# A fused S4D, attention and 8-bit feed-forward block: the closing order of batches 13, 14 and 15 is rewritten, with three buffers for the turned 8-bit rows and filler matmuls on TensorE

## The chip, the cores and the metric

The kernel runs on one core of one Trainium2 chip. The metric is the device time of one execution in microseconds. Three runs of the kernel before gave 977.02 (median), 975.55 and 977.4. One further execution was profiled; it took 977.71.

## The reference, cut to what matters

Sixteen sequences ("batches" here, 0 to 15) of 128 rows by 1024 columns go through three layers. The change touches the last two only.

```python
h = _L0_tok_ref(...)                      # S4D kernel, float32
h = h + attention(_layernorm(h))          # 32 heads of 32 columns, causal softmax, then @ wo.T
h = h + ffn(_layernorm(h))

def ffn(x):                               # one row at a time
    amax = max(abs(x)); iscale = amax / 127.0
    q = clip(round(x / max(iscale, 1e-12)), -127, 127).astype(int8)
    return matmul(q, qweight_t) * iscale * wscale + bias
```

## The kernel before, in words

For each batch the second half of the program does: queries and keys (products with `wq`, `wk`, each float32 operand split into a high and a low fp16 part, so three matmuls for one), rotation on VectorE, scores, softmax, weighing of the values, the output product with `wo`, residual sum and layer norm, 8-bit rounding, the 8-bit product with `wf`, and the sum that goes to the output. Thirty-two heads are worked in eight waves of four heads. All engines run an order written out by hand, each in its own block (`block.sync`, `block.gpsimd`, `block.vector`, `block.scalar`, `block.tensor`), tied together by semaphores. For batches 1 to 14 a loop interleaves the stages of neighbouring batches; the closing section behind it, for batch 15 (`LAST`) and what is left of 13 and 14, is a list of single calls, and it is this list that the change rewrites.

One wave w of batch b passes through these steps: `maxima` (VectorE, lines 1275 to 1279: mask, maximum, bias), `probabilities` (ScalarE: four exponentials at line 1462, the high part at 1466), `probabilities_low` (GpSimd, line 1131), `probabilities_turned` (a DMA transpose on SP's queue, line 991), `weigh` (TensorE, twelve short matmuls at lines 1594 to 1596) and `normalise` (VectorE, lines 1287 and 1289). `weigh` of wave w first waits for the transpose of wave w and for the `normalise` of wave w-2, since two PSUM banks alternate. After waves 0 to 3, and again after waves 4 to 7, a half of the attention output is split (`outputs_high` on ScalarE, line 1471; `outputs_low` on GpSimd, line 1131) and turned (`outputs_turned`, line 999). `projected(b, hf, ks)` is the output product for the column half hf; with `first` (ks 0 to 3) it needs the first turned half and with `second` the other one. Each such call has 12 matmuls of 512 columns (line 282).

Behind it on VectorE: `residual(b, hf)` (line 1219, then half statistics at 214, and on the second half an aggregate at 218), the inverse root on GpSimd (`inverse_root`, lines 243 and 246), `residual_normed` (222), `row_largest` (1236), `quantise` (1240 to 1250; for batch 15 in two halves, 1246 and 1247), the DMA transpose of the 8-bit rows (`quantised_turned`, 1006; `last_quantised_turned`, 1012), `ffn` on TensorE (line 1605, eight matmuls of 512 columns per half) and `ffn_out` on VectorE (1300 and 1305). `store` and `last_stored` (948, 1017) send the result out. GpSimd's `add_bias` (1126) runs after `residual_normed`.

The closing order before, by engine. TensorE: `scores(15, 0)`, `keys`, waves 5 to 7 of batch 14, both `projected(14, hf, first)`, `scores(15, 1)`, waves 0 and 1 of batch 15, `projected(14, 0, second)`, wave 2, `projected(14, 1, second)`, waves 3 to 6, `projected(15, 0, first)`, wave 7, both `ffn(13, hf)`, the other three `projected(15, ...)`, both `ffn(14, hf)`, then `ffn(15, ...)` in two parts. VectorE: `maxima` of wave 7, `quantise(13)`, `residual(14, 0)`, `normalise` of wave 4, `residual(14, 1)`, `normalise` of waves 5 to 7, `ffn_out(13, ...)`, `residual_normed(14)`, `quantise(14)`, both `residual(15, hf)`, `ffn_out(14, 1)`, `residual_normed(15)`, `quantise(15)`, `ffn_out(14, 0)`, `ffn_out(15, ...)`. SP: transposes of waves 6 and 7, `quantised_turned(13)`, `outputs_turned(15, 1)`, `store(13)`, `quantised_turned(14)`, the two last transposes, `store(14)`, the two last stores.

All 8-bit rows are turned into the one buffer `q8t`, so a transpose waits for the 8-bit product of the batch before (`f_full`). Batch 13's 8-bit product is scaled by `quant[:, 1:2]`, which `quantise(14)` overwrites; batch 14 has a copy of its own, `last_scale_of_ffn`.

## Time and profile before

| what | value |
|---|---|
| median of three runs | 977.02 us (975.55 to 977.4) |
| the profiled execution | 977.71 us, its span 975.7 us |
| TensorE matmuls busy | 889.5 us, 91% of the span |
| VectorE, ScalarE, GpSimd busy | 726.2, 492.7, 485.1 us |
| mean granted TensorE clock | 0.965 of full |

The profile counts time from the start of the span. "Granted clock" 1.00 is 2.4 GHz and 0.50 is 1.2 GHz. Matmul durations overlap (their pipeline is modelled), so the time of a row of matmuls is read from the start of the first to the end of the last, as the merged rows have it. In a timeline the number in brackets is how long the engine sat idle before the row, and what ended the wait. The part that the change touches begins at about 905 us.

### The profile page before, as it was taken

The numbers are of one execution on the slowest core, as the hardware profiler recorded it, in microseconds if no ns is written. First come the engines' busy times: TensorE is split into PE (matmuls) and PEld (weight loads), VectorE is DVE, ScalarE is ACT, GpSimd is POOL, SyncE is SP. The second block draws the span as 40 slices with busy tenths as digits, with TensorE's granted clock in tenths as the row PEclk, the third lists the DMA queues.
The fourth block names the chain that finished last, engine by engine and source line by source line (L and its number), as shares of the span: only waits on it lengthen the run. The fifth ranks groups of instructions, "written<-read, shape, count | busy, mean of one in ns | idle before, by whom it ended". The sixth has DMA issues, their size and how long they took to land.

```text
span 975.7 us, 18995 instructions
## 1 busy us (share of the span) xinstructions
PE 889.5 (91%) x6976; PEld 456.4 (47%) x6976; DVE 726.2 (74%) x1398; ACT 492.7 (51%) x1053; POOL 485.1 (50%) x531
## 2 busy tenths in 40 slices
PE   1668999999989896999999999999999999999864
PEld 0254555466534453445444444454445444544431
DVE  7999879976431656777787787777876877778775
ACT  6874438556312565455455455554554555545520
POOL 3172336476534344465455564654545546545641
PEclk9788999999989997999999999999999999999978
DMA  9944675666665977978888987878899889887952
GB/s 337 389 141 119 193 209 154 191 197 185 198 164 159 196 139 174 177 154 163 162 132 163 164 158 153 156 158 166 128 173 158 157 153 158 155 169 134 172 114 65
DMA packets 370939, 165.50 MB, mean 170 GB/s; under 512 B 324640, under 2 KB 353056, under 8 KB 370848
## 3 DMA queue, kind: packets, MB, share of 16 engines
q1 hardware_dynamic: 370848, 164.30, 77.2%
q8 instruction: 55, 0.90, 0.4%
q14 instruction: 36, 0.29, 0.1%
HBM read 50.87 MB, written 33.69 MB: 87 GB/s over the span
## 4 chain that ended last, share of the span: by engine, by line
PE 50%; DVE 9%; DMA 4%; ACT 3%; POOL 3%; issue 2%; SPq 1%; ACTq 0%; DVEq 0%
PE pj L282 40%; PE pj L1605 4%; PE sc L1584 2%; DVE negmax L1277 2%; DVE sc L1275 1%; DMA xt<-x_dram 1%; ACT pr L1462 1%; PE ops L282 1%; PE ops L1594 1%; POOL wt L1131 1%; PE ops L1596 1%; PE ops L1595 1%; DMA xs<-x_dram 1%; POOL qs L1131 1%; DVE quant L1236 1%
## 5 line engine op out<-in xcount | busy, mean ns | idle before, releaser
L282 PE MATMUL pj<-wt,xt 128*128 128x512 f16 x1440 | 328.1, 384 | 14.2 <-DMA xt<-xs 10.6
L1131 POOL TENSOR_TENSOR wt<-pr,wt 128x512 f16<-128x512 f32 x128 | 152.6, 1193 | 211.8 <-ACT wt L1466 211.8
L1462 ACT ACTIVATE pr<-sc,negmax 128x128 f32<-128x128 f32 x512 | 146.2, 368 | 218.0 <-DVE negmax L1279 217.7
L282 PEld LDWEIGHTS pj<-wt,xt 128*128 128x128 f16 x1440 | 139.0, 99 | 178.1 <-issue 18.1
L282 PE MATMUL pj<-wt,xs 128*128 128x512 f16 x768 | 174.9, 381 | 3.3 <-DVE qr L1257 2.0
L282 PE MATMUL pj<-wt,ot 128*128 128x512 f16 x768 | 175.7, 383 | 0.1
L1131 POOL TENSOR_TENSOR qs<-qr,qs 128x512 f16<-128x512 f32 x64 | 88.5, 1382 | 73.9 <-ACT qs L1455 69.3
L282 PEld LDWEIGHTS pj<-wt,xs 128*128 128x128 f16 x768 | 72.6, 98 | 87.4 <-issue 3.6
L282 PEld LDWEIGHTS pj<-wt,ot 128*128 128x128 f16 x768 | 73.1, 98 | 85.4 <-issue 3.5
L1275 DVE TENSOR_TENSOR sc<-sc,cst 128x512 f32<-128x512 f32 x128 | 87.9, 687 | 7.0 <-PE sc L1584 6.6
L1277 DVE TENSOR_REDUCE negmax<-sc 128x4 f32<-128x512 f32 x128 | 88.5, 691 | 4.4
L1255 DVE SCALAR_TENSOR_TENSOR qr<-pj,coef,sinp 128x256 f32<-128x256 f32 x64 | 30.8, 480 | 76.5 <-ACT sinp L1443 40.4
L1466 ACT ACTIVATE wt<-pr 128x512 f16<-128x512 f32 x128 | 80.7, 630 | 4.0
L243 POOL TENSOR_TENSOR st<-st,cst 128x1 f32<-128x1 f32 x128 | 37.9, 296 | 69.2 <-DVE st L218 61.6
L497 POOL TENSOR_TENSOR wt<-wt 128x1024 f16<-128x1024 f32 x24 | 54.5, 2284 | 35.2 <-ACT wt L741 35.2
L1605 PE MATMUL pj<-wf,q8t 128*128 128x512 bf16 x240 | 58.4, 389 | 6.2 <-DMA q8t<-wt 6.2
L1594 PE MATMUL ops<-vh,wt 128*128 128x33 f16 x512 | 52.3, 179 | 11.1 <-DVE o L1289 7.6
L262 POOL TENSOR_TENSOR xs<-kl,xs 128x1024 f16<-128x1024 f32 x15 | 43.6, 2905 | 34.6 <-ACT xs L257 34.6
L834 PE MATMUL ps_k<-wf,fa 128*128 128x128 f32 x256 | 53.2, 291 | 8.0 <-DVE wt L520 7.9
L275 DVE SCALAR_TENSOR_TENSOR vl<-pj,vh 128x512 f16<-128x512 f32 x30 | 20.6, 687 | 48.8 <-ACT vh L268 48.6
L1594 PEld LDWEIGHTS ops<-vh,wt 128*128 128x128 f16 x512 | 43.2, 96 | 25.6 <-DMA wt<-wt 7.6
L834 PE MATMUL ps_k<-wf,wt 128*128 128x128 f32 x256 | 52.2, 287 | 0.0
(174 smaller groups left out, 1355.0 us busy)
## 6 DMA issues: line engine op xcount, KB each, us to landing
kl<-k_dram SPq DMA_DIRECT2D x22, 512.0 KB, 4.5
k_dram<-kst SPq DMA_DIRECT2D x32, 256.0 KB, 2.9
x_dram<-xs SPq DMA_DIRECT2D x15, 512.0 KB, 3.0
vh_dram<-vh SPq DMA_DIRECT2D x16, 264.0 KB, 2.7
vh<-vh_dram SPq DMA_DIRECT2D x32, 132.0 KB, 2.6
wt<-in_L_attn_wv SPq DMA_DIRECT2D x8, 512.0 KB, 7.0
wt<-in_L_attn_wk SPq DMA_DIRECT2D x8, 512.0 KB, 16.0
wt<-in_L_attn_wq SPq DMA_DIRECT2D x8, 512.0 KB, 9.6
```

The source lines that it names most:

```text
L243: pool.tensor_tensor(*step).then_inc(pch, 1)
L262: pool.tensor_tensor(both(halves, 1), split(rows_), both(halves, 0), ALU.subtract).then_inc(x_low, 1)
L282: last = pe.matmul(bank, a(k), wt[:, m, k, hf, part], start=(k, n) == (0, 0), stop=(k, n) == (NA - 1, 2))
L497: pool.tensor_tensor(dst[:, :, 1], staged(j).rearrange("p (f n) -> p f n", f=2), dst[:, :, 0], ALU.subtract).then_inc(tile_low, 1)
L834: last = pe.matmul(o, f[:, q % 2, h].rearrange("p c a -> p (c a)"), mags[:, q % 2, h].rearrange("p s t -> p (s t)"), start=f is fa, stop=f ...
L1131: pool.tensor_tensor(out_, full, high, ALU.subtract).then_inc(done, 1)
L1275: dve.tensor_tensor(s4, s4, mask.unsqueeze(1).to_broadcast([P, 4, P]), ALU.add).then_inc(masked, 1)
L1277: dve.tensor_reduce(negmax[:, w], s4, AX_X, ALU.max, negate=True).then_inc(max_found, 1)
L1462: last = act.activation(pr[:, g % 2, j], sc[:, w % 4, j], ACT.Exp, bias=negmax[:, w, j:j + 1])
L1466: act.activation(psp[:, g % 3, 0], pr[:, g % 2].rearrange("p j t -> p (j t)"), ACT.Copy).then_inc(ph_rdy, 1)
L1594: pe.matmul(oview[:, g % 2, at:at + HD + 1], pt[:, g % 3, 0, j], vh[:, h], start=True, stop=False)
L1605: last = pe.matmul(ffn_bank(b, hf), q8t[:, k], wf[:, k, hf * HALF:(hf + 1) * HALF], start=k == 0, stop=k == NA - 1)
```

## The change

The first output product no longer stands between waves 6 and 7: all eight waves of batch 15 are weighed first, then the four `projected(15, ...)` calls follow, then `ffn(13, ...)`, `ffn(14, ...)` and `ffn(15, ...)`. A new helper `keep_clock(bank, n)` issues n matmuls of 512 columns whose result nobody reads: six after wave 5, six after wave 6, eight and ten between the 8-bit product of batch 14 and that of batch 15. TensorE's wait for the exponentials of wave 5 stands ahead of wave 3 now. On VectorE `normalise(14, 5)` goes ahead of `keys_rotated(15, 1)`; both `residual(14, hf)` and waves 4 and 5 go ahead of `quantise(13)`; a copy of batch 13's scale is added; `ffn_out(13, ...)` moves from before `residual_normed(14)` to behind it, one half before `residual_normed(15)` and one after `quantise(15)`; both `ffn_out(14, ...)` go behind `quantise(15)`. Batches 13 and 14 get turned buffers of their own (in the space of `wk`, so their transposes wait for the last keys product instead of `f_full`), batch 15 keeps `q8t`, and the product of batch 13 is scaled into the space of `qs`. On SP `store(13)` goes behind the two last transposes. GpSimd's and ScalarE's orders stay.

```diff
@@ -118,6 +118,7 @@
         vl = sb("vl", [P, HEADS, HD], F16)
         pj = ctx.enter_context(nc.psum_tensor("pj", [P, 2, HALF], F32))
         AHEAD = 2
+        LAST_Q8 = NB - 2
         blocks = wt[:].rearrange("p m k f r n -> p (m k) (f r n)").bitcast(F32)
         mats = [wv, wk, wq, wo]
         w_in = [sem(f"w_in{j}") for j in range(4 * NA)]
@@ -856,10 +857,13 @@
         rden = sb("rden", [P, 2, 4])
         coef = sb("coef", [P, 5])
         quant = sb("quant", [P, 3])
-        last_scale_of_ffn = sb("last_scale_of_ffn", [P, 1])[:]
+        last_scales_of_ffn = sb("last_scales_of_ffn", [P, 2])
         pt = wt[:, V, 1:4].rearrange("p b f r n -> p b (f r n)")[:, :, 0:2 * 4 * P].rearrange("p b (r j t) -> p b r j t", r=2, t=P)
         psp = wt[:, V, 4:7].rearrange("p b f r n -> p b (f r n)")[:, :, 0:2 * 4 * P].rearrange("p b (r n) -> p b r n", r=2)
         last_ot = wt[:, V, 7].rearrange("p f r n -> p (f r n)").rearrange("p (f r k t) -> p f r k t", f=2, r=2, t=P)
+        last_products = qs[:].rearrange("p a r n -> p (a r n)").bitcast(F32)
+        last_q8t = {LAST_Q8 + n: wt[:, K, n].rearrange("p f r n -> p (f r n)").bitcast(BF16)[:, 0:L].rearrange("p (k t) -> p k t", t=P)
+                    for n in range(2)}
         last_rows_out = wt[:, Q, 0].rearrange("p f r n -> p (f r n)").bitcast(F32)
         q8 = wt[:, V, 0, 0].rearrange("p r n -> p (r n)").bitcast(BF16)
         sc = ctx.enter_context(nc.psum_tensor("sc", [P, 4, 4, P], F32))
@@ -894,6 +898,10 @@
         FFN_ORDER = [(0, 1)] * NB
         FFN_ORDER[LAST - 1] = (1, 0)
 
+        def turned_q8(b):
+
+            return last_q8t[b] if b >= LAST_Q8 else q8t[:]
+
         def stream(b):
 
             return last_rows_out if b == LAST else (hb, kl)[b % 2]
@@ -1002,14 +1010,16 @@
             def quantised_turned(b):
 
                 sp.wait_ge(q8_rdy, b + 1)
-                need(sp, f_full, 2 * b)
-                sp.dma_start_transpose(q8t[:], q8).then_inc(q8_turned, 16)
+                if b < LAST_Q8:
+                    need(sp, f_full, 2 * b)
+                else:
+                    sp.wait_ge(k_full3, 2 * NB)
+                sp.dma_start_transpose(turned_q8(b), q8).then_inc(q8_turned, 16)
 
             def last_quantised_turned(hf):
 
                 sp.wait_ge(last_q8[hf], 1)
-                sp.wait_ge(f_full, 2 * LAST)
-                sp.dma_start_transpose(q8t[:, 4 * hf:4 * hf + 4], hs_(q8, hf)).then_inc(last_q8_turned[hf], 16)
+                sp.dma_start_transpose(turned_q8(LAST)[:, 4 * hf:4 * hf + 4], hs_(q8, hf)).then_inc(last_q8_turned[hf], 16)
 
             def last_stored(hf):
 
@@ -1106,10 +1116,10 @@
                 probabilities_turned(LAST, w)
             quantised_turned(LAST - 2)
             outputs_turned(LAST, 1)
-            store(LAST - 2)
             quantised_turned(LAST - 1)
             for hf in range(2):
                 last_quantised_turned(hf)
+            store(LAST - 2)
             store(LAST - 1)
             for hf in range(2):
                 last_stored(hf)
@@ -1292,8 +1302,8 @@
             def ffn_out(b, hf):
 
                 place, n = FFN_ORDER[b].index(hf), 2 * b + FFN_ORDER[b].index(hf) + 1
-                product_ = qr[:, hf] if b == LAST - 1 else hs_(tmp, hf)
-                factor = last_scale_of_ffn if b == LAST - 1 else quant[:, 1:2]
+                product_ = {LAST - 2: hs_(last_products, hf), LAST - 1: qr[:, hf]}.get(b, hs_(tmp, hf))
+                factor = last_scales_of_ffn[:, b - LAST + 2:b - LAST + 3] if b in (LAST - 2, LAST - 1) else quant[:, 1:2]
                 if b == 0 and hf == 0:
                     dve.wait_ge(rows_in, 32)
                 dve.wait_ge(f_full, n)
@@ -1389,9 +1399,10 @@
             residual(LAST - 2, 1)
             for w in range(2):
                 maxima(LAST, w)
+            normalise(LAST - 1, 5)
             keys_rotated(LAST, 1)
             maxima(LAST, 2)
-            for w in range(5, WAVES):
+            for w in range(6, WAVES):
                 normalise(LAST - 1, w)
             maxima(LAST, 3)
             residual_normed(LAST - 2)
@@ -1404,27 +1415,30 @@
             for w in range(2, 4):
                 normalise(LAST, w)
             maxima(LAST, 7)
+            for hf in range(2):
+                residual(LAST - 1, hf)
+            for w in range(4, 6):
+                normalise(LAST, w)
             quantise(LAST - 2)
-            residual(LAST - 1, 0)
-            normalise(LAST, 4)
-            residual(LAST - 1, 1)
-            for w in range(5, WAVES):
+            dve.tensor_copy(last_scales_of_ffn[:, 0:1], quant[:, 1:2]).then_inc(ffn_scale_rdy, 1)
+            for w in range(6, WAVES):
                 normalise(LAST, w)
-            for hf in range(2):
-                ffn_out(LAST - 2, hf)
-            dve.wait_ge(out_rdy, LAST - 1)
+            dve.wait_ge(ffn_scale_rdy, 1)
             residual_normed(LAST - 1)
             row_largest(LAST - 1)
             quantise(LAST - 1)
-            dve.tensor_copy(last_scale_of_ffn, quant[:, 1:2]).then_inc(ffn_scale_rdy, 1)
+            dve.tensor_copy(last_scales_of_ffn[:, 1:2], quant[:, 1:2]).then_inc(ffn_scale_rdy, 1)
             for hf in range(2):
                 residual(LAST, hf)
-            dve.wait_ge(ffn_scale_rdy, 1)
-            ffn_out(LAST - 1, 1)
+            dve.wait_ge(ffn_scale_rdy, 2)
+            dve.wait_ge(k_turned, 16 * 2 * NB)
+            ffn_out(LAST - 2, 0)
             residual_normed(LAST)
             row_largest(LAST)
             quantise(LAST)
-            ffn_out(LAST - 1, 0)
+            ffn_out(LAST - 2, 1)
+            for hf in FFN_ORDER[LAST - 1]:
+                ffn_out(LAST - 1, hf)
             for hf in range(2):
                 ffn_out(LAST, hf)
 
@@ -1602,9 +1616,14 @@
                 if b == 0:
                     pe.wait_ge(w8_rdy, NA)
                 for k in ks:
-                    last = pe.matmul(ffn_bank(b, hf), q8t[:, k], wf[:, k, hf * HALF:(hf + 1) * HALF], start=k == 0, stop=k == NA - 1)
+                    last = pe.matmul(ffn_bank(b, hf), turned_q8(b)[:, k], wf[:, k, hf * HALF:(hf + 1) * HALF], start=k == 0, stop=k == NA - 1)
                 if NA - 1 in ks:
                     last.then_inc(f_full, 1)
+
+            def keep_clock(bank, n):
+
+                for _ in range(n):
+                    pe.matmul(bank, wt[:, K, 2, 0, 0, 0:P], wt[:, K, 2, 0, 0], start=True, stop=True)
 
             oview = ops[:].rearrange("p b k t -> p b (k t)")
 
@@ -1708,20 +1727,27 @@
             projected(LAST - 1, 0, second)
             weigh(LAST, 2)
             projected(LAST - 1, 1, second)
-            for w in range(3, 7):
+            pe.wait_ge(p_rdy, WAVES * LAST + 6)
+            for w in range(3, 6):
                 weigh(LAST, w)
-            pe.wait_ge(p_rdy, WAVES * LAST + 6)
-            projected(LAST, 0, first)
+            keep_clock(score_bank(0), 6)
+            weigh(LAST, 6)
+            keep_clock(score_bank(0), 6)
             weigh(LAST, 7)
-            for hf in range(2):
-                pe.wait_ge(op_taken, 2 * (LAST - 1) + hf + 1)
-                ffn(LAST - 2, hf)
-            projected(LAST, 1, first)
-            for hf in range(2):
-                projected(LAST, hf, second)
-            pe.wait_ge(p_rdy, WAVES * NB)
-            for hf in FFN_ORDER[LAST - 1]:
-                ffn(LAST - 1, hf)
+            for part in (first, second):
+                for hf in range(2):
+                    projected(LAST, hf, part)
+            for b in (LAST - 2, LAST - 1):
+                for hf in FFN_ORDER[b]:
+                    if b == LAST - 2:
+                        pe.wait_ge(op_taken, 2 * (LAST - 1) + hf + 1)
+                    else:
+                        pe.wait_ge(p_rdy, WAVES * NB)
+                    ffn(b, hf)
+            pe.wait_ge(o_normed, WAVES * NB)
+            keep_clock(oview[:, 0], 8)
+            pe.wait_ge(last_q8[0], 1)
+            keep_clock(oview[:, 0], 10)
             for part in range(2):
                 pe.wait_ge(last_q8_turned[part], 16)
                 for hf in range(2):
```

## Rows read from the trace of the kernel before

**Rows 1.** TensorE by stretch: us, matmul time (count), granted clock, DMA share, GB/s

```profile
915.04:918.45 3.41, 3.41 (x10) 0.50 0.89 167
918.45:932.10 13.65, 10.55 (x144) 1.00 0.85 154
932.10:942.34 10.24, 5.91 (x36) 0.50 0.66 102
942.34:962.82 20.48, 15.32 (x81) 1.00 0.20 51
962.82:969.64 6.82, 4.21 (x10) 0.50 0.39 115
```

**Rows 2.** timeline of TensorE: start, us, operation, [idle before <- releaser]

```profile
913.77 0.18 PE L1594 MATMUL ops<-vh,wt 128*128 128x33 f16 x1 [3.77 <-DVE o L1289]
...
914.08 7.03 PE L282 MATMUL pj<-wt,ot 128*128 128x512 f16 x24
...
936.95 0.19 PE L1594 MATMUL ops<-vh,wt 128*128 128x33 f16 x1 [3.80 <-DVE o L1289]
...
937.28 5.24 PE L282 MATMUL sc<-wt 128*128 128x512 f16 x12
...
946.12 7.93 PE L282 MATMUL sc<-wt 128*128 128x512 f16 x36
...
965.43 5.69 PE L1605 MATMUL pj<-wf,q8t 128*128 128x512 bf16 x16 [6.25 <-DMA q8t<-wt]
```

**Rows 3.** chain that ended last, 905 to 976 us: start, us, what

```profile
918.35 4.27 DMA ot<-osp
...
962.96 2.42 DMA q8t<-wt
```

**Rows 4.** timeline of VectorE up to the last wave

```profile
910.80 0.48 DVE L1255 SCALAR_TENSOR_TENSOR qr<-pj,coef,sinp 128x256 f32<-128x256 f32 x1 [0.93 <-ACT sinp L1443]
...
928.66 0.18 DVE L1287 RECIPROCAL rden<-ops 128x4 f32<-128x4 f32 x1 [0.34 <-PE ops L1596]
...
931.57 1.74 DVE L1249 TENSOR_SCALAR tmp<-tmp,quant 128x1024 f32<-128x1024 f32 x1
...
934.92 0.74 DVE L1219 SCALAR_TENSOR_TENSOR hb<-pj,coef,hb 128x512 f32<-128x512 f32 x1
...
936.31 0.17 DVE L1287 RECIPROCAL rden<-ops 128x4 f32<-128x4 f32 x1
...
942.85 0.18 DVE L1287 RECIPROCAL rden<-ops 128x4 f32<-128x4 f32 x1 [3.63 <-PE ops L1596]
```

**Rows 5.** timeline of VectorE behind the last wave

```profile
955.60 0.21 DVE L218 BATCH_NORM_AGGREGATE st<-st 128x2 f32<-128x12 f32 x1
...
957.57 0.75 DVE L1300 SCALAR_TENSOR_TENSOR qr<-sc,last_scale_of_ffn,wsc 128x512 f32<-128x512 f32 x1 [1.76 <-PE sc L1605]
...
958.96 0.81 DVE L222 TENSOR_SCALAR tmp<-wt,st 128x1024 f32<-128x1024 f32 x1
...
963.71 0.74 DVE L1300 SCALAR_TENSOR_TENSOR qr<-sc,last_scale_of_ffn,wsc 128x512 f32<-128x512 f32 x1
...
970.30 0.75 DVE L1300 SCALAR_TENSOR_TENSOR tmp<-pj,quant,wsc 128x512 f32<-128x512 f32 x1 [5.12 <-PE pj L1605]
...
972.47 0.69 DVE L1305 TENSOR_TENSOR wt<-wt,tmp 128x512 f32<-128x512 f32 x1
```

**Rows 6.** transposes issued at 907.7 and at 932.8 us, us from issue to landing

```profile
wt<-wt SPq DMA_TRANSPOSE x1, 4.7
...
wt<-wt SPq DMA_TRANSPOSE x1, 3.5
```

**Rows 7.** timeline of SP's queue

```profile
932.79 2.96 SPq L991 DMA_TRANSPOSE wt<-wt  x2
...
945.29 1.23 SPq L999 DMA_TRANSPOSE wt<-osp  x1
```

**Rows 8.** timeline of GpSimd: the last step of the last inverse root

```profile
957.87 0.19 POOL L246 TENSOR_TENSOR st<-st 128x1 f32<-128x1 f32 x1
```

## The prediction

> **What bounds the kernel now.** I read the windows of TensorE with its clock first, then the timelines of TensorE and VectorE, then the chain that ended last, and only from 905 us on, since the change touches nothing before. Up to there TensorE is busy without a break. Behind it the kernel alternates between waits and products that run slowly because of them. The windows [rows 1] show granted clocks of 0.50 in three stretches: 3.4 us behind the idle time that ended at 913.77, 10.2 us from 932.1 to 942.3, and 6.8 us from 962.8 to 969.6; elsewhere it is 1.00. In the timeline [rows 2] 12 output products at the low level take 5.24 us (0.437 each) and 36 at the high one 7.93 us (0.220 each), so a product at half clock costs 0.217 us more.
>
> Three waits set the end. First, wave 6 begins only at 936.95, idle 3.80 us before, released by VectorE [rows 2]: `normalise` of wave 4 stands behind `quantise(13)`, which takes from 931.57 to 934.9 for its two large steps alone, and behind `residual(14, 0)` [rows 4]. The first output product then runs 5.24 us at half clock between waves 6 and 7, so VectorE gets wave 7 at 942.85 after 3.63 us of nothing [rows 4]. Second, `ffn_out(14, 1)` starts at 957.57 and holds `residual_normed(15)` until 958.96 [rows 5], while the inverse root was ready at 958.06 [rows 8]. Third, the last 8-bit product starts at 965.43 behind 6.25 us of idle time, at the low clock [rows 1, 2].
>
> **Ahead of wave 4 nothing is won.** `normalise(14, 5)` fits into the 0.93 us in which VectorE waits at 910.80 [rows 4]. That frees wave 7 of batch 14, which today waits for it until 913.77 [rows 2]; next it is held by its own transpose, issued at 907.7 and landed 4.7 us later [rows 6], at 912.4. So the 24 products that start at 914.08 [rows 2] start at about 912.7, and at full clock take 5.2 us instead of 7.03: scores(15, 1) about 3 us earlier. But `projected(14, 0, second)` needs the turned second half of batch 14, a transpose issued at 918.35 and landed at 922.62 [rows 3]. Its makers (the rotation of the keys, GpSimd's low parts, SP's three transposes ahead of it) stay in order and time. TensorE had reached it at the same moment, so the 3 us become idle time there. Wave 3's `normalise` stays at 928.66 [rows 4], and with it ScalarE's `outputs_high(15, 0)`, the last two waves' exponentials and their transposes. The earlier wait for wave 5's exponentials is covered: their maxima come earlier than now; without this cover, waves 3 to 7 would queue behind it. Term: 0; as a gain at most 3 us, as a loss see the second rival.
>
> **Wave 7.** VectorE is through with the last maxima at 931.1, three tiny steps ahead of 931.57 [rows 4]. Two residuals follow, 1.4 us for the first (934.92 to 936.31 [rows 4]) and 1.6 with the aggregate, so `normalise` of wave 4 ends near 934.6 and no longer counts. Wave 6 is then held by its transpose: the pair is issued from 932.79 on, the second near 934.5 [rows 7], each landing 3.5 us later [rows 6], so 936.3 and 938.0. The idle time before wave 6 is still over 4 us (the fillers behind wave 5 end near 931.5), as long as those of 3.77 and 3.80 us that went with a drop [rows 1, 2]. So I take the low clock: six fillers at 0.437 = 2.6 us, wave 7 at 939.2 and its `normalise` done at 940.2, against 943.36 (0.5 us behind 942.85 [rows 4]). Term: -3.15. Bounds: with the clock kept, fillers of 1.3 us, wave 7 is held by its transpose, 938.0: -4.4.
>
> **Output products.** 48 of them from 939.5. TensorE is busy without a break from 936.3; rows 2 and 1 show the clock back 4.5 us after the start at 914.0, 5.1 after 937.3 and 4.2 after 965.4. I take 5.1, so 941.4: 4.4 products at 0.437, 19.6 at 0.22 to 945.7. The second turned half of batch 15 was issued at 945.29 [rows 7], with 3.15 taken off and 3.5 to land at 945.6, so it doesn't hold them. The other 24 end at 950.9, against 954.05 [rows 2]. The term stays at -3.15. Bounds: clock back at once, 950.4; 1.7 us later than assumed, 951.7.
>
> **The 8-bit work of 13 and 14.** `quantise(13)` now runs behind wave 5 and is over by 938; `residual_normed(14)`, `row_largest` and `quantise(14)` take VectorE to about 945.6, even if GpSimd's bias sum slows them as 931.57 is slowed [rows 4] (1.74 us; 3.4 for the pair). `residual(15, 0)` can't start before 948.3, so 2.7 us of cover remain; without it each microsecond would be one. The copy of a scale (one element per partition) is in that cover. The turned buffers cost nothing: they only take away waits for `f_full`. From the last output product to the end of the inverse root it is 4.0 us now (954.05 to 958.06 [rows 8]); `ffn_out(13, 0)` fits in that, its product being ready 1.8 us after 950.9. So `residual_normed(15)` starts at 954.95, where it was 958.96 [rows 5]: another -0.85, together -4.0.
>
> **The last product.** The first transposed half was issued at 962.96 and took 2.42 us [rows 3]: now 958.96 to 961.4. TensorE does 32 8-bit products from 950.9 (7.0 us, to 957.9) and 18 fillers (3.9 us), ending at 961.8: they hold the last product back by 0.4 us and keep its clock. Twelve products at 0.22 give the first half at 964.4, where `ffn_out(15, 0)` stood at 970.30 [rows 5]: -5.9. VectorE has meanwhile three `ffn_out` more than before ahead of it, less the one that stood there at 963.71 [rows 5]: three of 1.4 us each (970.30 to 973.16 is 2.86 for two [rows 5]) from 959.8 to 964.0, covered by 0.4 us. If TensorE were quicker, VectorE would be late next. `store(13)` and `store(14)` now leave near 961 and 964, the last two at 965.8 and 967.2. Before, `store(14)` was long gone. The DMA share was 0.20 to 0.39 here [rows 1], so I add 0.1 us, bounds 0 and 0.5.
>
> **Sum.** -3.15 - 0.85 - 1.9 (the last product) + 0.1 = -5.8. The profiled execution took 977.71 (2.0 around its span), 0.7 above the median of the runs. 977.71 - 5.8 = **971.9 us**; set against the median it would be 971.2.
>
> **Rivals.** *The new idle time costs the clock* (0.30). The 24 products end at 917.9; the scores and two waves take at most 1.5 us (today they lie between 921.1 and 922.62 [rows 2, 3]). From about 919.2 on TensorE waits, and behind it stand 24 products that now run at 1.00 [rows 1]. For it: 3.8 us idle took the clock at 915 [rows 1, 2]. Against it: the gap is 3.4, and if the clock already drops in the gap before (910 to 912.4), the slow products there are hidden, as today. Price: 3.4 us at half clock as at 915.04 [rows 1] cost 1.7 us; if it stays low for longer, 3. Wave 3 and all behind it move by that: -4.1 to -2.8, so 973.6 to 974.9. The Trainium skill's page "TensorE: Matmul & The Clock Gate", section "HAM oscillation — how this bites in real kernels", speaks against the change at this place: idle time between bursts makes the next burst start cold, every time anew. By that rule the result would be 973.6; the rows at 915 agree with it, though at a slightly longer gap.
>
> *The fillers do more than assumed* (0.07): the clock holds past 932, wave 7 at 938.0 and all 48 products at 0.22: they end at 948.9, and the whole is -7.5 us: 970.2.
>
> *The last fillers don't hold the clock* (0.10), because the wait for the transpose comes between them and the product: 12 products at 0.437 are 2.6 us more, so -3.2: 974.5.
>
> *Nothing comes of it* (0.05): if wave 7 were held by something that rows don't show (its values, its PSUM bank), TensorE would do the same work in the same span, and only the 0.85 us at 958 and the fillers' 2.2 remain as a possible gain, both eaten by the three sums that VectorE now does behind `quantise(15)` (4.2 us): 976 to 978.
>
> *Slower* (0.04): the clock falls ahead of 922.6 and stays low through both `projected(14, ..., second)` and the first 24 products of batch 15. 24 x 0.217 = 5.2 and another 19.6 x 0.217 = 4.3 us: +3.7, so 981.4. It decides from 27 products at the low clock on (27 x 0.217 = 5.8). Against it: no stretch of unbroken work shows the low clock for over 5.1 us.
>
> **Numbers.** The forecast itself has 0.44. Low end: the better rival 0.7 lower for the median, 969.4. High end: the costlier form of the clock rival, 974.9. Two in 10 stay outside. A measurement here can tell about 0.2%, 2 us: faster means under 975.07. The forecast and the first three rivals make 0.91; in 0.04 of it the dear form of the first and the third meet (-5.8 + 3 + 2.6, a change of 0.2 us), so faster is 0.87. Same is these 0.04 and 0.04 of the case in which nothing comes of it; slower is the last rival and the other 0.01.
>
> **What the new profile would show.** Wave 7's twelve short matmuls right behind six fillers near 939, and VectorE's idle time before that `normalise` gone down; no granted clock of 0.50 behind 945; `residual_normed(15)` directly behind the inverse root near 955; the last product starting near 961.8 and its 12 products in 2.6 us. It is wrong if `normalise` of wave 3 comes later than 928.7, if the 48 products start behind 940, or if VectorE is still in `ffn_out(14, 0)` when the last product is done.

## The result, and the profile after

The changed kernel took 970.15 us, the median of seven runs (967.72 to 973.32); the kernel before, on the same chips, 977.25 (975.04 to 978.52). The ratio of runs on the same chip is 0.9938, 95% interval 0.9919 to 0.9958: 6.1 us less, between 4.1 and 7.9. (The two medians themselves lie 7.1 us apart; the ratio is used here.) The forecast was 971.9, range 969.4 to 974.9. The profiled execution took 969.14, its span 967.3.

From the page of the changed kernel, its span, TensorE's line and the granted clock in 40 slices:

```profile
span 967.3 us, 19055 instructions
...
PE 889.6 (92%) x7006; PEld 456.1 (47%) x7006; DVE 725.3 (75%) x1399; ACT 492.6 (51%) x1053; POOL 485.3 (50%) x531
...
PEclk9888999999999997999999999999999999999899
```

TensorE is as busy as before (889.5 us then): the 30 filler matmuls add work, and matmuls that no longer run at half clock take it away.

The two spans can't be compared as they stand. The instructions up to the closing section are the same, but they took a different time. A mark that both kernels have is the aggregate of batch 13's statistics (VectorE, line 218, now 219). Before, and after with the rows that answer to [rows 4, 5]:

```profile
905.86 0.21 DVE L218 BATCH_NORM_AGGREGATE st<-st 128x2 f32<-128x12 f32 x1
```

```profile
903.91 0.21 DVE L219 BATCH_NORM_AGGREGATE st<-st 128x2 f32<-128x12 f32 x1
...
937.30 0.18 DVE L1297 RECIPROCAL rden<-ops 128x4 f32<-128x4 f32 x1 [1.09 <-PE ops L1610]
...
940.39 2.17 DVE L1259 TENSOR_SCALAR tmp<-tmp,quant 128x1024 f32<-128x1024 f32 x1
...
952.70 0.81 DVE L223 TENSOR_SCALAR tmp<-wt,st 128x1024 f32<-128x1024 f32 x1 [1.17 <-POOL st L247]
...
961.99 0.75 DVE L1310 SCALAR_TENSOR_TENSOR tmp<-pj,quant,wsc 128x512 f32<-128x512 f32 x1 [0.28 <-PE pj L1619]
```

The mark stands at 905.86 before and at 903.91 after: 1.95 us of the 8.4 us between the spans arose ahead of anything that was changed. From the mark to the end ("closing section" from here on) it was 69.84 us and is 63.39: **6.45 us less**. Across the 14 traces of this study the mark lay between 901.89 and 908.63, so all traces are read from their mark.

The timeline of TensorE after, as in [rows 2]:

```profile
911.28 0.21 PE L1608 MATMUL ops<-vh,wt 128*128 128x33 f16 x1 [3.24 <-DMA wt<-wt]
...
911.65 8.04 PE L283 MATMUL pj<-wt,ot 128*128 128x512 f16 x24
...
921.01 2.75 PE L283 MATMUL pj<-wt,ot 128*128 128x512 f16 x12
...
931.49 0.21 PE L1608 MATMUL ops<-vh,wt 128*128 128x33 f16 x1 [1.48 <-DMA wt<-wt]
...
931.85 2.60 PE L1626 MATMUL sc<-wt 128*128 128x512 f16 x6
...
935.20 0.19 PE L1608 MATMUL ops<-vh,wt 128*128 128x33 f16 x1 [0.74 <-DMA wt<-wt]
...
935.51 1.45 PE L1626 MATMUL sc<-wt 128*128 128x512 f16 x6
...
937.11 5.34 PE L283 MATMUL sc<-wt 128*128 128x512 f16 x24
942.83 5.35 PE L283 MATMUL sc<-wt 128*128 128x512 f16 x24 [0.38 <-DMA wt<-osp]
...
954.93 4.14 PE L1626 MATMUL ops<-wt 128*128 128x512 f16 x18
959.18 3.63 PE L1619 MATMUL pj<-wf,wt 128*128 128x512 bf16 x16
```

and single microseconds of TensorE after, in the columns of [rows 1]:

```profile
910.00:911.00 1.00, 0.00 (x0) 0.66 0.91 192
...
917.00:918.00 1.00, 1.00 (x5) 0.93 1.04 201
...
930.00:931.00 1.00, 0.01 (x1) 0.90 0.92 176
...
934.00:935.00 1.00, 0.45 (x2) 0.90 1.18 235
```

Four things stand in these rows. Wave 7 of batch 14 waited for its transpose until 911.28, the clock fell at 910.3, and the 24 products took 8.04 us. Behind them nothing waited: the second half of batch 14's output product began at once, 17.10 us behind the mark (16.81 before). Ahead of wave 6 the clock was low only from 930.8 to 934.2. The 48 output products took 11.07 us, 0.38 of it waiting for the turned second half. And the 18 fillers run from 954.93 straight into the last product at 959.18, whose 16 matmuls take 3.63 us instead of 5.69 [rows 2].

### The profile page after: what moved, and what is told of

The parts are those of the page before. It is cut to its first block, busy times and chain, and to the rows that moved or that the text cites. A ratio compares the mean times of both kernels' runs of the same rounds, so it can differ in the third digit from the quotient of the medians.

```text
span 967.3 us, 19055 instructions
## 1 busy us (share of the span) xinstructions
PE 889.6 (92%) x7006; PEld 456.1 (47%) x7006; DVE 725.3 (75%) x1399; ACT 492.6 (51%) x1053; POOL 485.3 (50%) x531
## 4 chain that ended last, share of the span: by engine, by line
PE 47%; DVE 10%; DMA 5%; POOL 3%; ACT 3%; issue 2%; SPq 2%; DVEq 0%; ACTq 0%
PE pj L283 37%; PE pj L1619 4%; DMA xs<-x_dram 2%; DVE negmax L1287 2%; DVE sc L1285 2%; PE sc L1598 2%; DMA wt<-wt 2%; ACT pr L1476 1%; PE ops L283 1%; POOL wt L1141 1%; PE ops L1608 1%; POOL hb L1136 1%; DVE hb L1315 1%; PE ops L1610 1%; PE ops L1609 1%
## 5 line engine op out<-in xcount | busy, mean ns | idle before, releaser
L1608 PE MATMUL ops<-vh,wt 128*128 128x33 f16 x512 | 52.3, 179 | 8.1 <-DMA wt<-wt 8.1
L1619 PE MATMUL pj<-wf,q8t 128*128 128x512 bf16 x224 | 52.7, 379 | 0.0
L1610 PE MATMUL ops<-vh,wt 128*128 128x33 f16 x512 | 51.6, 178 | 0.0
```

What stands on the lines that cost most here:

```text
L1608: pe.matmul(oview[:, g % 2, at:at + HD + 1], pt[:, g % 3, 0, j], vh[:, h], start=True, stop=False)
L1610: last = pe.matmul(oview[:, g % 2, at:at + HD + 1], pt[:, g % 3, 1, j], vh[:, h], start=False, stop=True)
L1619: last = pe.matmul(ffn_bank(b, hf), turned_q8(b)[:, k], wf[:, k, hf * HALF:(hf + 1) * HALF], start=k == 0, stop=k == NA - 1)
```

## The experiments

Twelve further runs were made: ten new kernels, one of them twice, and the changed kernel again. They ran in groups of four beside the kernel before, each group on one chip, with 5 to 12 executions each. The kernel before beside them had a median of 976.83 us (group A of the table), 977.28 (B) and 975.98 (C). The ratio is each run's against the kernel before beside it; all other columns compare across chips. The closing sections come from one trace each. A fence below shows TensorE's timeline of that run's trace unless the text says otherwise.

| run | group | median us | ratio to before (95%) | closing section us | wave 7's normalise starts, from the mark |
|---|---|---|---|---|---|
| before |  | 977.25 | 1 | 69.84 | 36.99 |
| after |  | 970.15 | 0.9938 (0.9919 to 0.9958) | 63.39 | 33.39 |
| without the last fillers | A | 972.66 | 0.9969 (0.9952 to 0.9987) | 65.69 | 34.10 |
| without the fillers at wave 6 | A | 970.39 | 0.9943 (0.9926 to 0.9961) | 65.16 | 33.54 |
| old order with the last fillers | A | 975.41 | 0.9987 (0.9976 to 0.9998) | 68.04 | 37.26 |
| product between the waves | A | 974.69 | 0.9993 (0.9980 to 1.0005) | 65.50 | 35.41 |
| the same again | C | 972.74 | 0.9970 (0.9957 to 0.9984) | 68.31 | 35.29 |
| sums ahead of residual_normed(15) | B | 973.61 | 0.9964 (0.9948 to 0.9981) | 66.13 | 34.01 |
| normalise(14, 5) back | B | 971.47 | 0.9942 (0.9927 to 0.9958) | 63.97 | 33.89 |
| quantise(13) back | B | 971.13 | 0.9942 (0.9925 to 0.9958) | 64.32 | 34.31 |
| after, again | C | 971.74 | 0.9954 (0.9936 to 0.9972) | 66.57 | 36.47 |
| after without any filler | C | 973.03 | 0.9971 (0.9956 to 0.9987) | 65.92 | 32.81 |
| waves 6 and 7 first | B | 968.79 | 0.9911 (0.9895 to 0.9927) | 62.92 | 32.79 |
| the same, more fillers | C | 967.94 | 0.9917 (0.9900 to 0.9935) | 61.27 | 31.20 |

**Without the last fillers.**

```diff
-            pe.wait_ge(o_normed, WAVES * NB)
-            keep_clock(oview[:, 0], 8)
-            pe.wait_ge(last_q8[0], 1)
-            keep_clock(oview[:, 0], 10)
```

> The changed kernel without the 18 filler matmuls ahead of the last 8-bit product. Theory (the fillers keep TensorE's clock over the 4 us in which it would wait): the last product begins in the same place behind its transpose, but its first 12 matmuls take about 4.8 us as in the kernel before instead of 2.8, so about 2.0 to 2.5 us more than the changed kernel's 970.2: 972.2 to 972.7, ratio 0.995 to 0.996. Rival (the clock stays up over 4 us of idle time by itself, the fillers are worth nothing): 970.2, ratio 0.993.

Timeline of TensorE:

```profile
934.85 2.72 PE L1626 MATMUL sc<-wt 128*128 128x512 f16 x6
...
937.74 2.24 PE L1626 MATMUL sc<-wt 128*128 128x512 f16 x6
...
962.20 5.31 PE L1619 MATMUL pj<-wf,wt 128*128 128x512 bf16 x16 [4.09 <-DMA wt<-wt]
```

and of VectorE:

```profile
966.57 0.75 DVE L1310 SCALAR_TENSOR_TENSOR tmp<-pj,quant,wsc 128x512 f32<-128x512 f32 x1 [1.84 <-PE pj L1619]
```

The last product stands behind 4.09 us of waiting and takes 5.31 us for 16 matmuls; its first half was ready 4.4 us after the start (VectorE's row at 966.57), against 2.8 in the changed kernel. The closing section is 2.3 us longer, but 0.7 of that was there before the removed lines could matter: wave 7 stood 0.7 us later, and `residual_normed(15)` started 49.51 us behind the mark instead of 48.79. From there to VectorE's first sum of batch 15 it took 10.85 us, where the changed kernel takes 9.29: the last fillers are worth 1.6 us. The theory holds by the trace, at less than the 2.0 to 2.5 us expected; the ratio is above what was expected, and its interval (from 0.9952) takes it in.

**Without the fillers at wave 6.**

```diff
-            keep_clock(score_bank(0), 6)
             weigh(LAST, 6)
-            keep_clock(score_bank(0), 6)
             weigh(LAST, 7)
```

> The changed kernel without the 12 fillers around wave 6. Theory (the fillers cost nothing where they stand, and bring the clock back ahead of the 48 output products, which otherwise start at the low one): wave 7 starts with its transpose, at most 0.2 us earlier, and the 48 products need 12.5 to 14.5 us instead of 10.7, so 2 to 3.5 us more than 970.2: 972 to 973.7, ratio 0.995 to 0.9965. Rival (the six behind wave 6 hold wave 7 back, as my prediction had it): 1 us less, 969, or no difference.

```profile
935.16 0.21 PE L1608 MATMUL ops<-vh,wt 128*128 128x33 f16 x1 [1.50 <-DMA wt<-wt]
...
936.41 0.21 PE L1608 MATMUL ops<-vh,wt 128*128 128x33 f16 x1 [0.74 <-DMA wt<-wt]
...
936.78 12.69 PE L283 MATMUL sc<-wt 128*128 128x512 f16 x48
```

Wave 6 and wave 7 both waited for their transposes, wave 7 at 32.97 us behind the mark, where the changed kernel had 32.89. That is no proof that the fillers held nothing back, since this trace was 0.55 us late already at wave 3 (its `normalise` 23.63 us behind the mark, 23.08 in the changed kernel). From the start of wave 6 to that of wave 7 it is 1.25 us here, behind a wait for the transpose; in the changed kernel it is 1.60 (935.20 to 936.80), with no wait ahead of wave 7. So the second six fillers held wave 7 back by about 0.35 us even at full clock. The 48 products then took 12.69 us, 1.6 more than in the changed kernel, and the closing section is 1.8 us longer. The medians show none of it (970.39 against 970.15). The theory on the products is right in the trace; that the fillers are worth the expected 2 us or more in the mean of executions is not confirmed.

**The old order with the last fillers**: the kernel before with the helper and the four lines of the first diff added ahead of its last 8-bit product.

> The kernel before with nothing but the 18 fillers between the 8-bit products of batch 14 and 15. Theory (the clock in the last product is worth 2 us in whatever order the rest stands): 977.25 - 2.2 = 975.0, ratio 0.9975 to 0.998; the last product starts at the same time and its first 12 matmuls take 2.8 us. The fillers end before the last transpose lands, so they hold nothing back. Rival (the gain of the change comes from the fillers for the most part): 972 or less.

```profile
964.06 2.33 PE L1612 MATMUL ops<-wt 128*128 128x512 f16 x10 [2.08 <-DVE wt L1247]
966.50 3.63 PE L1605 MATMUL pj<-wf,q8t 128*128 128x512 bf16 x16
```

The second group of fillers waits 2 us for the rounding and runs into the last product, which takes 3.63 us. Its closing section is 1.8 us shorter, and by the ratio it is 1.3 us faster (0.2 to 2.3). From `residual_normed(15)` to the first sum of batch 15 it takes 9.29 us, as in the changed kernel, instead of 11.34. All eleven traces with the last fillers have 9.27 to 9.31 there; the two of the new order without them have 10.85 and 10.87. So the clock in the last product is worth 2.05 us in the old order and 1.6 in the new one. The larger part of the gain must then be the order; the kernel without any filler, further down, shows it directly.

**The first output product back between waves 6 and 7**, run twice:

```diff
             weigh(LAST, 6)
-            keep_clock(score_bank(0), 6)
+            projected(LAST, 0, first)
             weigh(LAST, 7)
...
```

The other three output products follow wave 7. The edit takes the second six fillers out as well.

> The changed kernel with the first output product put back between wave 6 and wave 7, where the second six fillers stood. Theory (the place of the 12 products sets when wave 7 is weighed, and this sets when the second half is turned): wave 7 comes 1.3 us later at full clock (12 products of 0.22 in place of 6 fillers), the turned half lands 1.3 us later and the last 24 products wait for it: 1.0 to 1.5 us more, 971.3 to 971.7, ratio 0.994 to 0.9945. If the order of wave 7 is what the change lives on, as my prediction had it, 2.5 us or more: 972.7. Rival (the output products themselves are the bound and the turned half is hidden): within 0.3 us of 970.2.

> The first output product between waves 6 and 7 again. Its first trace was 2.1 us longer than the changed kernel's from batch 13's aggregate on (65.5 against 63.4), its median 4.5 us longer. If the wait for the turned half is all (2.0 us of it in that trace), the ratio is 2 to 3 us above that of the changed kernel on the same chip: 0.995 to 0.9965. If the clock is lost in that wait in other executions, so that later products run slowly too, it stays at 4 to 5 us: 0.998 or more.

First trace, then the one of the second run:

```profile
938.83 3.35 PE L283 MATMUL sc<-wt 128*128 128x512 f16 x12
...
948.05 5.35 PE L283 MATMUL sc<-wt 128*128 128x512 f16 x24 [2.97 <-DMA wt<-osp]
```

```profile
942.71 8.29 PE L283 MATMUL sc<-wt 128*128 128x512 f16 x24 [2.97 <-DMA wt<-osp]
```

Wave 7's `normalise` starts 2.0 us later than in the changed kernel, and the 24 second-half products wait 2.97 us for the turned half: 2.1 us in the first trace. In the second the clock fell in that very wait (at 941.86) and the same 24 products took 8.29 us instead of 5.35: 4.9 us in all. So one kernel has two patterns, 2 and 5 us above the changed kernel's first trace. The ratios lie between and around these: 0.0055 (5.4 us) above the changed kernel's first ratio, and in the second run 0.0016 (1.6 us) above the changed kernel's on the same chip, below the 2 to 3 us expected. The place of the product is a cause, by both traces and by the first pair of ratios, whose intervals don't meet (those of the second pair overlap). Its size in the mean stays open, between 1.6 and 5.4 us.

**The sums of batches 13 and 14 ahead of `residual_normed(15)`.**

```diff
-            ffn_out(LAST - 2, 0)
+            for hf in range(2):
+                ffn_out(LAST - 2, hf)
+            ffn_out(LAST - 1, 1)
             residual_normed(LAST)
...
```

Behind `quantise(15)` only `ffn_out(LAST - 1, 0)` is left ahead of batch 15's own sums.

> The changed kernel with the second sum of batch 13 and the first of batch 14 back ahead of batch 15's residual_normed on VectorE. Theory (VectorE waits there for TensorE's product of batch 14, which ends 0.6 us behind the inverse root, and then sums for 1.4 us): residual_normed(15) starts about 2.0 us later and the last product with it; the two sums fewer behind quantise(15) give nothing back, since the last product's own 2.8 us hide one of them and the wait for it the other. 970.2 + 2.0 = 972.2, ratio 0.9955 to 0.996; from batch 13's aggregate to the end of the span 65.3 us, where the changed kernel has 63.4. Rival (the shorter queue of sums behind quantise(15) gives it back): within 0.5 us of 970.2.

Timeline of VectorE:

```profile
953.75 0.75 DVE L1310 SCALAR_TENSOR_TENSOR qs<-pj,last_scales_of_ffn,wsc 128x512 f32<-128x512 f32 x1 [0.15 <-PE pj L1619]
...
955.47 0.75 DVE L1310 SCALAR_TENSOR_TENSOR qr<-sc,last_scales_of_ffn,wsc 128x512 f32<-128x512 f32 x1 [0.25 <-PE sc L1619]
...
956.87 0.81 DVE L223 TENSOR_SCALAR tmp<-wt,st 128x1024 f32<-128x1024 f32 x1
```

The second sum of 13 and the first of 14 stand one after the other ahead of `residual_normed(15)`, which starts 51.50 us behind the mark instead of 48.79. 2.7 us, of which 0.6 were there at wave 7 already; 2.1 are the sums. The end moves by 2.7: nothing is given back. The ratio, 0.9964, is 2.2 us above that of the next two kernels on the same chip.

**`normalise(14, 5)` back** behind `keys_rotated(LAST, 1)` and `maxima(LAST, 2)`.

> The changed kernel with normalise of wave 5 of batch 14 back behind the rotation and the third maxima. Theory (wave 7 of batch 14 was held by its transpose as well, and what is won there ends at the turned outputs of batch 14): the 24 products start 0.5 to 2 us later and the second half of batch 14's output product 0 to 1 us later: within 0.7 us of 970.2, ratio 0.993 to 0.9945. Rival (the earlier start is a part of the gain): 1.5 us or more on top.

```profile
912.73 7.03 PE L283 MATMUL pj<-wt,ot 128*128 128x512 f16 x24
```

The 24 products start 8.30 us behind the mark (8.22 before, 7.74 after), and the second half of the output product starts at 16.73 (17.10 after), earlier and not 0 to 1 us later as expected, since the 24 products took 7.03 us here and 8.04 in the changed kernel. The closing section is 0.6 us longer, the ratio 0.9942 against 0.9938: no difference that could be told. As forecast, this edit is worth nothing.

**`quantise(13)` back** ahead of the residuals of batch 14 and of `normalise` for waves 4 and 5.

> The changed kernel with quantise(13) back ahead of both residuals of batch 14 and of the normalise of waves 4 and 5. Theory of the traces (wave 6 is held by its transpose, 33.2 us behind the aggregate of batch 13, hardly later than by VectorE's old order, 31.1 in the kernel before; so the order on VectorE is worth little): wave 6 unchanged, wave 7 by 0 to 0.5 us later, 970.2 to 970.8, ratio 0.993 to 0.9945. Rival, my prediction's reading (VectorE's order held wave 6): 1.5 us or more on top, 971.7.

```profile
935.57 0.18 PE L1607 MATMUL ops<-vh,wt 128*128 128x33 f16 x1 [3.06 <-DVE o L1299]
...
935.87 2.63 PE L1625 MATMUL sc<-wt 128*128 128x512 f16 x6
```

Wave 6 starts 30.99 us behind the mark, released by VectorE; in the changed kernel it starts at 31.29, released by its transpose. The two releases lie within 0.3 us of each other, so taking one away leaves the other. Wave 7 is 0.9 us later all the same, where 0 to 0.5 were expected: behind the wait of 3.06 us the second six fillers ran at half clock, 2.63 us instead of 1.45. The closing section is 0.9 us longer, and the ratio of 0.9942 can't be told from 0.9938. My reading that VectorE's order held wave 6 was right as a row and worth nothing as a price.

**The changed kernel once more.**

> The changed kernel once more, beside three others on one chip. 970.2 within 1 us, ratio 0.993 to 0.9945; the place of the clock's fall and rise differs from the first trace, the order of the waits does not: wave 7's normalise 33 to 34 us behind batch 13's aggregate.

Timeline of TensorE, the mark on VectorE, and TensorE's single microseconds:

```profile
910.78 5.34 PE L283 MATMUL pj<-wt,ot 128*128 128x512 f16 x24
...
920.73 5.30 PE L283 MATMUL pj<-wt,ot 128*128 128x512 f16 x12 [3.12 <-DMA ot<-osp]
...
926.21 3.00 PE L283 MATMUL pj<-wt,ot 128*128 128x512 f16 x12
```

```profile
904.03 0.21 DVE L219 BATCH_NORM_AGGREGATE st<-st 128x2 f32<-128x12 f32 x1
```

```profile
919.00:920.00 1.00, 0.00 (x0) 0.96 0.46 98
920.00:921.00 1.00, 0.27 (x1) 0.50 1.22 242
```

Here the 24 first-half products ran at full clock (5.34 us), TensorE then waited 3.12 us for the turned outputs of batch 14, the clock fell at 919.9 and the next 12 products took 5.30 us instead of 2.75. Wave 3's `normalise` is 2.4 us later (25.51 us behind the mark instead of 23.08), wave 6 starts 1.5 us later, and wave 7's `normalise` is 3.1 us later (36.47 instead of 33.39): behind a wait of 4.86 us ahead of wave 6 the second six fillers took 2.72 us instead of 1.45, and wave 7's own transpose landed as they ended. The closing section takes 66.57 us. This is the first rival of the prediction, in the kernel as it stands. The expectation that wave 7 would come at 33 to 34 us was wrong, and the median is 1.6 us above 970.15 instead of within 1 (1.6 us by the ratios, too).

**The changed kernel without any filler** (both diffs above).

> The changed kernel without any of its 30 fillers. Theory (the last 18 are worth 2.3 us, the 12 around wave 6 up to 1.8 us in the output products, the order the rest): 2.3 to 4.1 us above the changed kernel, 972.5 to 974.3, ratio 0.9955 to 0.9975. Rival (the order gives all): ratio 0.994 or less.

```profile
938.69 12.50 PE L283 MATMUL sc<-wt 128*128 128x512 f16 x48
...
962.20 5.31 PE L1619 MATMUL pj<-wf,wt 128*128 128x512 bf16 x16 [4.10 <-DMA wt<-wt]
```

Closing section 65.92 us, 3.9 less than before; 2.5 us more than the changed kernel's better trace. Against the run that lacks the last fillers alone (65.69) the fillers at wave 6 gain only 0.2: there they ran mostly at the low clock (2.72 and 2.24 us, the first fence of the experiments), held wave 7 back by 1.3 us (34.10 against 32.81), and gave it back in the products. That is what the prediction had assumed for them. By the ratio the order alone brings 2.9 us (1.3 to 4.3), where the changed kernel on the same chip has 4.5; these 1.7 us for all 30 fillers are less than the 2.3 to 4.1 expected (the ratio itself is in its range), and the two intervals overlap, so the mean alone doesn't show them.

**Waves 6 and 7 first**: ScalarE's `outputs_high(15, 0)`, GpSimd's `outputs_low(15, 0)` and SP's `outputs_turned(15, 0)` go behind waves 6 and 7, and `maxima(15, 7)` goes ahead of `normalise` of waves 2 and 3. On SP, for instance:

```diff
-            for w in range(4, 6):
-                probabilities_turned(LAST, w)
-            outputs_turned(LAST, 0)
-            for w in range(6, WAVES):
+            for w in range(4, WAVES):
                 probabilities_turned(LAST, w)
+            outputs_turned(LAST, 0)
```

> The changed kernel with one more reordering: ScalarE, GpSimd and SP take waves 6 and 7 of batch 15 ahead of the first half of its outputs, and VectorE finds wave 7's maxima ahead of the normalise of waves 2 and 3. Theory (the way of waves 6 and 7 from exponentials to transposes sets when the output products start): both transposes are issued 1.0 to 1.8 us earlier, wave 7 is weighed 1 to 1.8 us earlier, and the end moves by 1.0 to 1.8 us: 968.4 to 969.2, ratio 0.991 to 0.992. Rival 1 (the turned first half, now behind both waves, lands later than wave 7 and holds the products): 970 to 971.5. Rival 2 (the six fillers behind wave 6, at the low clock now, take the place of the wait): 970.

```profile
931.03 2.65 PE L1619 MATMUL sc<-wt 128*128 128x512 f16 x6
933.48 0.23 PE L1601 MATMUL ops<-vh,wt 128*128 128x33 f16 x1
...
933.86 1.78 PE L1619 MATMUL sc<-wt 128*128 128x512 f16 x6
```

The ratio is 0.9911, and the interval (to 0.9927) lies below the changed kernel's point of 0.9938 (its interval, from 0.9919, overlaps). In the trace wave 7 is only 0.6 us earlier: the six fillers behind wave 5 ran at the low clock from 931.03, and wave 6 starts right as they end (933.48), with no wait of its own. The theory has a part, and so has the second rival, with the fillers behind wave 5 in the place of those behind wave 6.

**The same with six fillers behind each of waves 3, 4, 5 and 6.**

> Waves 6 and 7 first as in the run before, and six fillers behind each of waves 3, 4, 5 and 6. In the trace without them the clock was low from 27.9 to 31.4 us behind the aggregate, and the fillers behind wave 5 ran at it and ended only as wave 6 began. Theory (they held wave 6 back by up to 1 us, and with fillers behind waves 3 and 4 the clock stays up): no 0.50 between wave 3 and the output products, wave 7 0.5 to 1.2 us earlier than 32.8, ratio 0.990. Rival (wave 6 and 7 are held by their transposes alone): the ratio of the run without them, 0.991.

```profile
931.17 1.46 PE L1619 MATMUL sc<-wt 128*128 128x512 f16 x6
...
938.04 1.46 PE L1619 MATMUL sc<-wt 128*128 128x512 f16 x6
...
939.80 5.35 PE L283 MATMUL sc<-wt 128*128 128x512 f16 x24
...
945.36 5.35 PE L283 MATMUL sc<-wt 128*128 128x512 f16 x24 [0.20 <-DMA wt<-osp]
```

No low clock from wave 3 to the end of the last product; each of the four groups of fillers takes 1.45 or 1.46 us, wave 7's `normalise` starts 31.20 us behind the mark, the closing section takes 61.27 us, the shortest of all. The median, 967.94, is the lowest too, but by ratio (0.9917, to 0.9911 without these fillers) the two can't be told apart. On its chip the changed kernel had 0.9954 (from 0.9936), so this version, ending at 0.9935, is the faster one, by 3.6 us between the points. Waves 6 and 7 wait for nothing but the fillers ahead of them here, so fewer fillers might do better still; that was not tried.

## Why the prediction was right

**The sum.** -5.8 us was forecast against the profiled execution; its closing section measured -6.45, and the ratio says -6.1, between -4.1 and -7.9. The other 1.95 us of the spans' difference are no part of the change.

**Ahead of wave 4: 0.** Right in the net: `normalise` of wave 3 came 23.08 us behind the mark, before 22.80. Wave 7 of batch 14 was held next by its transpose, as forecast, though this landed at 911.2, 0.8 us later than forecast. What came earlier did not end at the turned outputs of batch 14 in this execution, but in slow products: the clock fell in the first gap, the 24 products started 0.5 us earlier and took 8.04 us instead of 7.03, and when they were through the turned outputs had landed (issued at 916.38, 4.2 us). This is the hidden form that the rival's text named. The stated reason shows in five other traces (the changed kernel again, and the kernels with the sums ahead, `quantise(13)` back, waves 6 and 7 first, and more fillers): there TensorE waits for the turned outputs, and the product starts 16.65 to 16.99 us behind the mark. The loss of 0.3 us meets, by 0.2, the first sign of being wrong (`normalise` of wave 3 later than 928.7, which is 22.84 behind the mark).

**Wave 7: -3.15, measured -3.6** (36.99 to 33.39 behind the mark). Close, but two steps of it were off, in opposite directions, so that part of the closeness is luck. The first is "The idle time before wave 6 is still over 4 us". The prediction had the fillers behind wave 5 end near 931.5, but wave 5 itself started only at 932.62 in TensorE's timeline before:

```profile
932.62 0.21 PE L1594 MATMUL ops<-vh,wt 128*128 128x33 f16 x1 [1.54 <-DMA wt<-wt]
```

In the changed kernel wave 5 started at 931.49, its fillers took 2.60 us at the low clock, and 0.74 us of idle time was left. The clock came back at 934.2, ahead of wave 6, so the second six took 1.45 us instead of 2.6. The second step is wave 6 itself, forecast 0.65 us earlier than before (936.3 against 936.95). It came 0.2 us later (31.29 us behind the mark against 31.09), since the 0.3 us lost ahead moved its transpose back, and this took 4.04 us where 3.5 were assumed. So lifting the first of the three waits, VectorE's hold on wave 6, gained nothing at wave 6; all of the gain lies between waves 6 and 7. What the product's place alone is worth, the two runs with it put back show: 2.1 us, or 4.9 where the wait that it opens costs the clock. What the order on VectorE is worth, the kernel with `quantise(13)` back shows: under 1 us, not separable from nothing. The prediction put both into one term and could not tell them apart.

**Output products: the end -3.15, measured -3.9.** Their last matmul ended 44.3 us behind the mark (948.18; before, 954.05 by [rows 2], which is 48.2). The clock was full from the first one, 11.07 us where 11.4 were forecast from 939.5 on; the turned half held them for 0.38, where I had 0.

**The 8-bit work of 13 and 14** stayed under its cover: VectorE was through at 943.4 and then waited 2.35 us for the output products, where 2.7 were forecast.

**The sums off the way: -0.85, measured -0.4.** `residual_normed(15)` starts 4.3 us earlier (53.10 to 48.79 behind the mark), the products having ended 3.9 earlier. VectorE's row shows the wait for the inverse root that now sets it (1.17 us, released by GpSimd). GpSimd's own steps took longer beside VectorE's sum. The first three of them, from GpSimd's timelines before and after:

```profile
955.89 1.09 POOL L243 TENSOR_TENSOR st<-st,cst 128x1 f32<-128x1 f32 x3 [4.81 <-DVE st L218]
```

```profile
950.03 1.55 POOL L244 TENSOR_TENSOR st<-st,cst 128x1 f32<-128x1 f32 x3 [8.01 <-DVE st L219]
```

All twelve traces in which `ffn_out(13, 0)` runs beside them have 1.55 us, the two of the old order 1.09. The prediction let the sum fit in beside the root and gave that no price.

**The last product: -1.9, measured -2.1.** From the start of `residual_normed(15)` to VectorE's first sum of batch 15 it was 11.34 us [rows 5] and is 9.29. The price of the low clock is there (965.43 to 970.30 was 4.87 us up to the first half [rows 2, 5], 959.18 to 961.99 is 2.81), and the fillers hold it back by under 0.1 us, not 0.4: the transpose was issued at 956.71 and took 2.42 us, and the product started at 959.18. Of the 2.05 us, 1.6 are the fillers; the kernel without them has 10.85 us here. The other 0.5 is there without any filler: in that kernel the product began at full clock (962.20) and the clock fell 1 us later, while before it was at 0.50 from the start [rows 1], so the first half took 4.37 us against 4.87. VectorE waited 0.28 us for the product (row 961.99): the cover of 0.4 us was as thin as forecast.

**The stores: +0.1, measured -0.1.** From the first sum of batch 15 to the end it was 5.40 us and is 5.31.

**The clock rival (0.30)** did not decide the profiled execution but did decide another one of the same kernel, at 3.2 us, just above the dear end of its price (1.7 to 3). The rule weighed there, of the Trainium skill's page "TensorE: Matmul & The Clock Gate", section "HAM oscillation — how this bites in real kernels", is that a wait between bursts makes the next burst start cold, each time. The second trace of the changed kernel agrees, with a gap of 3.12 us; in its first trace there was no gap at that place. The kernel with the product between the waves shows that it need not be so each time: the same wait of 2.97 us left the clock up in its first trace and lost it in the second. The chances of a single trace and of a median are different things: it was argued as if one of the two forms were the kernel's, and the median of seven may be a mixture of both. How often each occurs was not measured, since one execution of each run is traced. The slower rival, the low clock through both groups, was not seen.

## What to carry to other kernels

Where a wave, a turned half and a product follow each other through four engines, put what starts the long way (here wave 7) ahead of bulk work that nobody waits for yet, and move sums that only feed a store behind the last rounding. Matmuls whose result nobody reads cost nothing while TensorE would wait anyway and can save the half clock of what follows (1.6 and 2.05 us in the last product here), but only where they end before the wait does: at half clock six of them took 2.6 to 2.7 us instead of 1.45 and became the wait. Two releases that lie within 0.3 us of each other are worth nothing singly; look for the second one before a reordering is given a price.

## What the runs showed that was not expected

The same instructions, up to the mark, took from 901.89 to 908.63 us in 14 traces, a spread of 6.7 us; that is more than the change is worth, so a change in a closing section is read from a mark inside the trace.

The granted clock fell at different places in executions of one kernel: in the changed one at 910.3 with 3.24 us of waiting around it, in its second trace at 919.9 with 3.12 us. The loss was hidden in the first case and 3.2 us in the second. Fillers in the gap of 3.12 us might keep the clock there; no PSUM bank is wholly free at that point (two hold open sums, four the scores, two the results of waves), and this was not tried.
